# Nested tests for unused slot tiles, and banks of its own for the last attention tile

### What does this kernel compute?

```python
def _L0_xattn_ref(pcd_up, pcd_down, Wq, Wk, Wv, Wskip):
    q = jnp.einsum('oc,bcn->bon', Wq, pcd_up)
    k = jnp.einsum('oc,bcm->bom', Wk, pcd_down)
    v = jnp.einsum('oc,bcm->bom', Wv, pcd_down)
    ...
    energy = jnp.einsum('bcn,bcm->bnm', q, k) / scale
    attention = jax.nn.softmax(energy, axis=-1)
    x = jnp.einsum('bnm,bcm->bcn', attention, v)
    skip = jnp.einsum('oc,bcn->bon', Wskip, pcd_up)
    return skip + x

def _L0_ffn_ref(x, W_gate, b_gate, W_e, b_e):
    TOP_K = 2
    logits = x @ W_gate + b_gate
    _, top_idx = jax.lax.top_k(logits, TOP_K)
    y_all = jax.nn.relu(jnp.einsum('bsd,edh->bseh', x, W_e) + b_e)
    y = jnp.take_along_axis(y_all, top_idx[..., None], axis=2)
    return y.mean(axis=2)

x = x + _L0_xattn_ref(_layernorm(x, axis=-1), ctx_1024, ...)
x = x + _L0_ffn_ref(_layernorm(x, axis=-1), ...)
```

### What was edited?

The slot loops of GpSimd, ScalarE, VectorE and TensorE run tiles 0 to 15 without a test and then nest each further tile in the test of the one before it. GpSimd's load of a clash code goes inside the test. The last attention tile gets its accumulator in one energy bank and its turned rows in the keys' and values' bank, the logits of the last two tiles change banks, TensorE's last two tiles are written out in another order, and VectorE's and ScalarE's work on them is reordered.

```diff
--- before.py
+++ after.py
@@ -299,14 +299,30 @@
                 with eng.If(used > j):
                     work()
 
+        def used_tiles(eng, used, work, j):
+
+            for i in range(j, MIN_TILES):
+                work(i)
+
+            def rest(i):
+                with eng.If(used > i):
+                    work(i)
+                    if i + 1 < SLOT_TILES:
+                        rest(i + 1)
+
+            rest(MIN_TILES)
+
         def turned_rows(t):
-            return energy[:, 0, :] if t == NT - 1 else gate_bank[:]
+            return kv_bank[:] if t == NT - 1 else gate_bank[:]
+
+        def acc_of(t):
+            return energy[:, 0, :] if t == NT - 1 else acc[:]
 
         def logits_of(t):
             return logits_bank(t)[:, 0:E]
 
         def logits_bank(t):
-            return energy[:, 1, :] if t == NT - 1 else kv_bank if t == NT - 2 else small_bank
+            return acc if t == NT - 1 else energy[:, 1, :] if t == NT - 2 else small_bank
 
         def parts_of(t):
             return logits_bank(t)[:, P:2 * P]
@@ -452,14 +468,14 @@
             def landed(j):
                 pool.wait_ge(scattered[j % NG], 16 * (j // NG + 1))
 
-            def add_rows(j):
+            def add_rows(j, clash_code):
                 if j >= 3:
                     landed(j - 3)
                 if j >= 1:
-                    with pool.If(clashes[j] > 0):
+                    with pool.If(clash_code > 0):
                         if j >= 2:
                             landed(j - 2)
-                        with pool.If(clashes[j] > 1):
+                        with pool.If(clash_code > 1):
                             landed(j - 1)
                 pool.wait_ge(y_sb, j + 1)
                 pool.indirect_dma_start(out, bass.IndirectOffsetOnAxis(scatter_i[:, j:j + 1], 0),
@@ -474,12 +490,12 @@
             pool.wait_ge(residual_out, 16 * (NT - 2))
             pool.wait_ge(last_residual_out, 16 * 2)
             pool.wait_ge(clash_done, 1)
-            clashes = []
-            for j in range(SLOT_TILES):
+            def slot_tile(j):
                 if j + NX < SLOT_TILES:
                     if_used(pool, used, j + NX, lambda: gather(j + NX))
-                clashes.append(pool.value_load(clash_i[0:1, j:j + 1], min_val=0, max_val=2) if j else None)
-                if_used(pool, used, j, lambda: add_rows(j))
+                add_rows(j, pool.value_load(clash_i[0:1, j:j + 1], min_val=0, max_val=2) if j else None)
+
+            used_tiles(pool, used, slot_tile, 0)
 
         @block.scalar
         def _(act):
@@ -575,14 +591,16 @@
                 turned_copy(t)
                 if t + 3 < NT:
                     norm1(t + 3)
+                if t == NT - 1:
+                    parts_copy(NT - 3)
                 if t >= 1:
                     gate_copy(t - 1)
                 if t - 2 in ACT_NORM2:
                     norm2(t - 2)
-            norm2(NT - 2)
             gate_copy(NT - 1)
             parts_copy(NT - 2)
             parts_copy(NT - 1)
+            norm2(NT - 2)
             norm2(NT - 1)
             split_hi(HI_ROUTE)
             for t in range(NT):
@@ -606,11 +624,15 @@
 
             high_part(0)
             high_part(1)
-            for j in range(SLOT_TILES):
+            def slot_tile(j):
                 if j + 2 < SLOT_TILES:
                     if_used(act, used, j + 2, lambda: high_part(j + 2))
-                split_hi(HI_EACH)
-                if_used(act, used, j, lambda: mean_part(j))
+                if j < MIN_TILES:
+                    split_hi(HI_EACH)
+                mean_part(j)
+
+            used_tiles(act, used, slot_tile, 0)
+            assert hi_made[0] == PIECES * E
 
         @block.vector
         def _(v):
@@ -655,7 +677,7 @@
 
             def residual(t):
                 v.wait_ge(acc_ps, t + 1)
-                v.tensor_tensor(res[:, t, :], acc[:], res[:, t, :], ALU.add).then_inc(acc_used, 1)
+                v.tensor_tensor(res[:, t, :], acc_of(t), res[:, t, :], ALU.add).then_inc(acc_used, 1)
 
 
             def stats_2(t):
@@ -755,7 +777,7 @@
                     v.wait_ge(logits_ps, t - 1)
                 v.tensor_copy(parts[:, t % 2, :], parts_of(t)).then_inc(parts_sb, 1)
 
-            for t in range(NT):
+            for t in range(NT - 1):
                 before, after = t >= 1, t + 1 < NT
                 if t >= 3:
                     parts_copy(t - 3)
@@ -779,13 +801,15 @@
                     top_index(t - 3)
                 if after:
                     normalise(t + 1)
-            parts_copy(NT - 3)
-            mark_late(0)
-            name_kind(0)
-            residual(NT - 1)
-            stats_2(NT - 1)
-            mean_var2(NT - 1)
-            choose(0)
+            parts_copy(NT - 4)
+            scale_logits(NT - 4)
+            top(NT - 4)
+            top_index(NT - 4)
+            decide(0)
+            for t in range(NT - 2, NT):
+                residual(t)
+                stats_2(t)
+                mean_var2(t)
             for t in range(NT - 3, NT):
                 scale_logits(t)
                 top(t)
@@ -886,12 +910,17 @@
             left_of(1)
             split_lo(LO_FIRST)
             v.wait_ge(bias_loaded, 16 * 2)
-            for j in range(SLOT_TILES):
-                if_used(v, used, j, lambda: add_bias(j))
-                split_lo(1)
+            def slot_tile(j):
+                add_bias(j)
+                if j < MIN_TILES:
+                    split_lo(1)
                 if j + 2 < SLOT_TILES:
                     if_used(v, used, j + 2, lambda: left_of(j + 2))
-                split_lo(LO_EACH - 1)
+                if j < MIN_TILES:
+                    split_lo(LO_EACH - 1)
+
+            used_tiles(v, used, slot_tile, 0)
+            assert lo_made[0] == PIECES * E
 
         @block.tensor
         def _(pe):
@@ -945,11 +974,13 @@
                             mm.then_inc(energy_ps, 1)
 
             def skip(t):
-                if t >= 1:
+                if t == NT - 1:
+                    pe.wait_ge(exp_done, PAIR * NT)
+                elif t >= 1:
                     pe.wait_ge(acc_used, t)
                 for j in range(PAIR):
                     r = slice(j * C, (j + 1) * C)
-                    mm = pe.matmul(acc[r, :], wskip_twice[r, :], xn[r, t % NXN, :], start=True, stop=False)
+                    mm = pe.matmul(acc_of(t)[r, :], wskip_twice[r, :], xn[r, t % NXN, :], start=True, stop=False)
                 mm.then_inc(skip_ps, 1)
 
             def turn_probs(t):
@@ -966,7 +997,7 @@
                 for j in range(PAIR):
                     pe.wait_ge(turned_sb, PAIR * t + j + 1)
                     r = slice(j * C, (j + 1) * C)
-                    mm = pe.matmul(acc[r, :], kv[:, t // 2, 2 + t % 2, r], probsT[:, j, :], start=False, stop=True)
+                    mm = pe.matmul(acc_of(t)[r, :], kv[:, t // 2, 2 + t % 2, r], probsT[:, j, :], start=False, stop=True)
                 mm.then_inc(acc_ps, 1)
 
             def gate_sum():
@@ -979,7 +1010,7 @@
             def gate_turn(t):
                 pe.wait_ge(acc_used, t + 1)
                 if t == NT - 1:
-                    pe.wait_ge(exp_done, PAIR * NT)
+                    pe.wait_ge(kv_sb, NGRP + 1)
                 elif t >= 1:
                     pe.wait_ge(resT_sb, t)
                 for c in range(NCH):
@@ -990,9 +1021,9 @@
                 pe.wait_ge(gate_centred, 1)
                 pe.wait_ge(resT_sb, t + 1)
                 if t == NT - 1:
+                    pe.wait_ge(acc_used, NT - 1)
+                elif t == NT - 2:
                     pe.wait_ge(exp_done, PAIR * NT)
-                elif t == NT - 2:
-                    pe.wait_ge(kv_sb, NGRP + 1)
                 elif t >= 1:
                     pe.wait_ge(logits_used, t)
                 for c in range(NCH):
@@ -1017,28 +1048,30 @@
             skip(0)
             turn_probs(0)
             gate_sum()
-            for t in range(NT):
-                if t + 2 < NT:
-                    energies(t + 2)
+            for t in range(NT - 2):
+                energies(t + 2)
                 values(t)
-                if 2 <= t < NT - 1:
+                if t >= 2:
                     gate_logits(t - 2)
                 if t == 0:
                     keys_values(2)
                 if t == 2:
                     keys_values(3)
-                if t + 1 < NT:
-                    turn_probs(t + 1)
-                    skip(t + 1)
-                if t < NT - 2:
-                    gate_turn(t)
-                    if t >= 1:
-                        gate_parts(t - 1)
+                turn_probs(t + 1)
+                skip(t + 1)
+                gate_turn(t)
+                if t >= 1:
+                    gate_parts(t - 1)
+            skip(NT - 1)
+            turn_probs(NT - 1)
+            gate_logits(NT - 4)
+            values(NT - 2)
+            gate_parts(NT - 3)
+            values(NT - 1)
             gate_turn(NT - 2)
```

(9 more changed lines are left out.)

### What does the profiler show before the change?

The page is one execution under the profiler, slowest core; times in us unless marked ns, Lnnn a source line. Parts: engine busy times, 40 slices in busy tenths (PEclk is TensorE's granted clock), DMA queues, the critical chain, the costliest instruction groups (busy, mean ns, idle before and its releaser), DMA issues.

```text
span 154.7 us, 3063 instructions
## 1 busy us (share of the span) xinstructions
PE 133.4 (86%) x812; PEld 89.4 (58%) x812; DVE 105.1 (68%) x242; ACT 87.1 (56%) x252; POOL 86.9 (56%) x111
## 2 busy tenths in 40 slices
PE   6976999999999996797689999999999999998000
PEld 2343666465465433343268888888888888886000
DVE  0576788998898866899868998877888444532100
ACT  1268869999897936799815767422442224421100
POOL 7422257688678520200777587887878874445500
PEclk9998799999999999999999999999999999999955
DMA  3799999996303302994367486788887797367410
GB/s 83 251 367 356 385 386 389 385 393 240 136 4 136 138 0 87 323 335 142 89 189 209 125 142 133 123 153 166 164 146 149 140 142 108 31 83 99 66 18 0
DMA packets 14644, 27.11 MB, mean 175 GB/s; under 512 B 2849, under 2 KB 3873, under 8 KB 14497
## 3 DMA queue, kind: packets, MB, share of 16 engines
q0 software_dynamic: 4480, 9.44, 33.4%
q1 hardware_dynamic: 9504, 16.77, 30.6%
q10 hardware_dynamic: 640, 0.67, 1.6%
HBM read 18.49 MB, written 9.44 MB: 180 GB/s over the span
## 4 chain that ended last, share of the span: by engine, by line
PE 68%; DVE 10%; ACT 9%; issue 4%; DMA 2%; POOL 1%; POOLq 0%; DVEq 0%; ACTq 0%
PE energy L1084 36%; ACT probs L516 7%; PE turned L1074 6%; PE energy L942 5%; PE bank L969 4%; PE bank L952 4%; PE turned L961 3%; PE turned L902 3%; DMA xg<-normed_rows,gather_i 2%; PE bank L919 2%; DVE negmax L643 2%; DVE lo_hot L836 2%; PE bank L927 2%; PE bank L986 2%; DVE probs L653 1%
## 5 line engine op out<-in xcount | busy, mean ns | idle before, releaser
L465 POOL DMA_INDIRECT out_dram<-ysb,scatter_i x20 | 31.7, 1583 | 14.8 <-ACT ysb L605 11.9
L598 ACT CAST xgT_hi<-turned 128x512 fp32r<-128x512 f32 x20 | 11.7, 587 | 34.8 <-PE turned L1074 34.8
L449 POOL DMA_INDIRECT xg<-normed_rows,gather_i x20 | 20.6, 1029 | 16.7 <-DVE gather_i L842 10.9
L866 DVE TENSOR_TENSOR ysb<-energy,b_rep 128x512 f32<-128x512 f32 x20 | 13.8, 690 | 18.3 <-PE energy L1084 18.3
L516 ACT ACTIVATE probs<-energy,negmax 128x128 f32<-128x128 f32 x64 | 22.6, 380 | 4.9 <-DVE negmax L643 4.9
L1084 PE MATMUL energy<-w_hi,xgT_hi 128*128 x80 | 23.4, 414 | 0.4 <-ACT xgT_hi L598 0.4
L733 DVE TENSOR_TENSOR w_lo<-w_raw,w_hi 128x512 fp32r<-128x512 f32 x32 | 21.5, 680 | 0.7 <-issue 0.7
L1084 PE MATMUL energy<-w_hi,xgT_lo 128*128 x80 | 21.9, 395 | 0.0
L1084 PE MATMUL energy<-w_lo,xgT_hi 128*128 x80 | 21.5, 390 | 0.0
L546 ACT CAST w_hi<-w_raw 128x512 fp32r<-128x512 f32 x32 | 17.4, 617 | 0.0
L902 PE MATMUL turned<-idle_rows 128*128 128x512 f16 x58 | 16.1, 422 | 1.3 <-DVE idle_rows L622 1.3
(11 more groups left out here) (137 smaller groups left out, 192.4 us busy)
## 6 DMA issues: line engine op xcount, KB each, us to landing
w_raw<-in_L_ffn_W_e_dram SPq DMA_DIRECT2D x8, 1024.0 KB, 13.0
out_dram<-res SPq DMA_DIRECT2D x8, 256.0 KB, 3.2
normed_rows<-xn SPq DMA_DIRECT2D x8, 256.0 KB, 2.4
b_rep<-in_L_ffn_b_e_dram SPq DMA_DIRECT2D x1, 1536.0 KB, 7.3
res<-in_x_dram SPq DMA_DIRECT2D x1, 1024.0 KB, 10.9
res<-in_x_dram ACTq DMA_DIRECT2D x2, 256.0 KB, 4.0
res<-in_x_dram SPq DMA_DIRECT2D x1, 512.0 KB, 5.6
b_rep<-in_L_ffn_b_e_dram SPq DMA_DIRECT2D x1, 512.0 KB, 3.8
```

The lines of the kernel that those rows point to most:

```text
L449: pool.indirect_dma_start(xg[:, j % NX, :], None, rows2, bass.IndirectOffsetOnAxis(gather_i[:, j:j + 1], 0)).then_inc(gathered[j % NX], 16)
L465: pool.indirect_dma_start(out, bass.IndirectOffsetOnAxis(scatter_i[:, j:j + 1], 0), ysb[:, j % NG, :], None, bounds_check=TOKENS - 1, oob_ ...
L866: v.tensor_tensor(ysb[:, j % NG, :], energy[:, j % 2, :], b_rep[:, bass.ds(e, 1), :].rearrange("p b h -> p (b h)"), ALU.add).then_inc(y_bi ...
```

### How long did it take before?

| | us |
|---|---|
| time before, median of 3 | 156.47 |
| the profiled execution's own time | 156.43 |
| its span, first to last instruction | 154.7 |
| TensorE busy in it | 133.4 |
| VectorE busy in it | 105.1 |
| ScalarE busy in it | 87.1 |
| GpSimd busy in it | 86.9 |

### What happened to the run time?

The kernel now needs 3.2% less time.

The changed kernel took 152.14 us (median of 4, 150.84 to 152.25) where the kernel before took 156.48 us beside it: the ratio is 0.968, with a 95% interval of 0.9594 to 0.9765. That is 4.3 us less, inside the range that was given. The profiled execution took 152.12 us with a span of 150.4 us, where the span was 154.7 us.

What follows compares the result with a forecast made beforehand. GpSimd's queue and its drain were taken to bound the end, and the gather to wait for ScalarE and VectorE: 156.47 - 4.5 + 0.3 + 0.2 = 152.5 us, stated as 152.3 us, range 151.1 to 154.2.

Steps and rivals of the forecast that it cites:

- Which engine's tests count: End of the program: PE, ScalarE and VectorE test unused tiles while the last scatter is under way; GpSimd doesn't.
- What of the tests counts: GpSimd's queue behind the last scatter: eight clash-code loads, one per unused tile; nested, it makes one test before its drain.
- The DRAIN: End of GpSimd's queue: 3.34 us from the scatter instruction's end at 146.56, so ending at 149.9 instead of 154.4.
- The 0.3 us set aside for a slow jump out of the nest: End of GpSimd's loop: a slow jump over the long skipped body may take back some 0.3 us.
- 4.5 - 0.3 = 4.2 us: End of the program: GpSimd's drain ends 4.5 us earlier, less some 0.3 us for a slow jump.
- The strongest rival: End of the program: the drain's 3.34 us wait for something ending at 154.4 regardless; 157.0 us; chance of slower 0.03.
- The attention tail: Last attention tile before the routing: copy 0.6 us earlier, ScalarE's second norm adds 0.8 us, hi_token 0.2 us later.
- so this half costs 0.2 us: Attention tail: the gather waits for both ScalarE and VectorE, so ScalarE's later hi_token work costs 0.2 us.
- a cheap jump: End of GpSimd's loop: if the jump is cheap, a little less than 152.5 us; 152.3 us was said.

### Why was the prediction right, and which step missed?

**The main cause.** After the last scatter, GpSimd's queue went on through eight unused tiles, each with a load of its clash code from SBUF and a branch, and the program's end had to wait for that queue's DRAIN, the instruction at the common end of the program. With the loads gone the DRAIN ended 4.3 us earlier (154.4 to 150.1), and from the start of the last scatter to the end, the tail, the kernel took 5.74 us instead of 9.69. With GpSimd's loop alone nested the tail was 5.6 us and the kernel took 152.3 us; with the attention part alone the tail stayed at 9.7 us and the kernel took 155.6 us, beside 156.2 us for the kernel before.

**Which engine's tests count: right.** The prediction had TensorE, ScalarE and VectorE test in the shadow of the last scatter. With their tests flat (each tile tested by itself) and GpSimd's nested, they drained at 143.4, 145.1 and 145.4 us, ahead of SyncE's 148.3.

**What of the tests counts: not told apart.** The prediction spoke of eight tests, each with its load, as one thing that nesting takes away. Flat tests with the load moved inside gave the same tail, 5.7 us. Of the 0.74 us from one unused tile to the next in the kernel before, a load with what follows it is 0.54 us (eight loads put back in a row) and the branch with its jump 0.2 us (the flat tests without loads). The Trainium skill, "DMA: Bandwidth & Descriptors", section "Latency and other measured facts", has a floor of about 600 ns for a tensor_load. Here a load's own record is 283 ns, and from one to the next it is 0.54 us, both below that floor; the measurement decides.

**The DRAIN: a cost where the queue comes late, a wait where it comes early.** The prediction let it cost its 3.34 us from the end of the scatter's instruction and so end 4.9 us after the scatter's start, 1.55 + 3.34. The cost holds for a late queue: in the three kernels whose queue came to it over 4 us after that start it took 3335 ns from its own start. In the changed kernel it started 0.2 us after the scatter and ended 5.48 us after it, 0.6 us later than the prediction had. In all five kernels whose queue came within 1.3 us it ended 1.48 us behind the start of SyncE's DRAIN, which waits for the scatter to land. The scatter's instruction was the same 1.55 us in all of them, while the way from its start to SyncE's DRAIN went from 3.89 to 4.00 us and the end of GpSimd's DRAIN with it, from 5.37 to 5.48 us. So the landing sets the end there, as far as traces show it; no run moved the landing on purpose. The 0.3 us set aside for a slow jump out of the nest weren't spent, and no run shows them. So the tail gave 3.95 us where 4.5 - 0.3 = 4.2 was forecast.

**The strongest rival, a DRAIN that ends at 154.4 whatever the tests do: refuted.** It ended at 150.1. That it is in part a wait was right, but for something that ended much sooner.

**The attention tail: wrong in sign.** The step that failed is "so this half costs 0.2 us": the earlier copy of tile 7's turned rows was to give ScalarE 0.6 us, its second norm behind the copies to take 0.8, and the gather to wait for ScalarE's hi_token. Two things in it missed (times counted from the start of tile 5's residual, the last large work alike in both kernels). First, the copy came 0.79 us earlier and the norms took 0.70 us more (1.52 instead of 0.82), so hi_token, ScalarE's part of the gather list, came 0.10 us earlier and not 0.2 later. Second, by the chain that ended last, hi_token didn't set the gather in the kernel before. There the chain ran through VectorE: lo_hot, its part of the list, to 72.68 us of the trace, a weight split to 73.29, then the list. VectorE's work came 0.8 us earlier (the second "chosen" from 14.54 to 13.73 us), so the list gained 0.40 us until ScalarE became the one to wait for. With one weight split fewer ahead of hi_token in the changed kernel the list came another 0.42 us earlier, which shows that ScalarE set it there. Of the 0.40 us at the list 0.26 were left at the last scatter; with the attention part alone the first gather came 0.40 and the last scatter 0.27 us earlier.

**How near the number came is partly luck.** This half was better by some 0.45 us than forecast and the tail worse by 0.25 us, two errors of opposite sign that left 0.2 us. Another 0.09 us came from ahead of tile 5, which is not the change's. The sum was 152.5 us, the prediction lowered it to 152.3 for a cheap jump, and 152.14 was measured.

### What carries over to other kernels?

Behind the last useful instruction, look at the queues and not at the busy times: here 6.1 us of loads and branches on one queue stood in no row of busy time, and what showed them was the load's single line with its last start 5.4 us after the last scatter's. Not all of such a time comes back: 3.95 us of it did, since the end then waited for the scatter to land. Put a register load inside the test that decides whether its value is wanted; here that alone gave the whole gain, and nesting the tests on top of it gave nothing more. When one branch of a join gets earlier, ask which branch the chain went through before: here the join gained 0.40 us where the branch with slack gained 0.10.

### What did the runs show of the hardware that was not expected?

- GpSimd's DRAIN at the end took 3335 ns in each of three kernels in which the queue came to it more than 4 us after the start of the last indirect scatter. It took 4.1 to 5.2 us in the five where it came within 1.3 us, ending then 5.4 to 5.5 us after that start and 1.48 us behind the start of SyncE's own DRAIN, each time. So 1.3 us of GpSimd's queue behind its last scatter cost nothing here, and by an estimate from these figures (5.4 - 3.3) some 2 us would.
- The other queues' DRAINs took 7 to 486 ns. The Trainium skill, "VectorE: DVE Perf Modes", section "The DRAIN you can't avoid", puts the runtime's DRAINs at about 12 ns on all five engines. The 7 to 17 ns of TensorE, ScalarE, VectorE and SyncE in the kernels with flat loops on them agree; the 57 to 486 ns of the first three in kernels with nested loops and GpSimd's 3335 ns don't: the measurement decides.
- In one trace of the kernel with all tests nested and the old attention tail, the granted clock was at the 1.2 GHz level from about 62 to 68 us and the last scatter 1.7 us later; two of its four executions had that mean clock of 0.95, and so had one of four with GpSimd's loop alone nested (154.2 us). What made it fall in those and not in the others stays open.
